# A quarter to a half of a scan's output products on GpSimd instead of VectorE

### Which function is being tuned?

```python
# per batch element: L=2048 positions, 1024 features, DI=2048 inner channels, 16 states
x1 = x + layernorm(mamba(layernorm(x)))
y  = x1 + layernorm(layernorm(x1) @ W[idx] + b[idx])     # idx: argmax of gumbel logits

# mamba: xz = x @ W_in; u = silu(conv4(x half)); dt_in, B, C = split(u @ W_x)
dt = softplus(dt_in @ W_dt + b_dt)
h[l] = exp(dt[l] * A) * h[l-1] + dt[l] * B[l] * u[l]     # 16 states for each channel
yl   = sum_s h[l, s] * C[l, s] + u[l]                    # the product with C
out  = (yl * silu(z)) @ W_out
```

### What was edited?

In the last chunk, groups 0 and 2 of each tile (half of the products) and in chunks 0 to 2 group 0 of tiles 0 to 11 are multiplied by GpSimd: four 128x512 products each, in place, right where the scan wrote them. These scans write to buffers that are idle at the time (`hT` in the last chunk, the unused half of `dtin` in the others) and not to `hl`. That is 32 groups in the last chunk and 36 in the others, of 256. The order in which TensorE adds the groups changes, so that GpSimd's come later, the gate of the last chunk moves one step back, and the tail work between the steps gets new places, late ones in the last chunk above all.

```diff
+PRODS = {0: (0,), 1: (0,), 2: (0,), LASTC: (0, 2)}
...
+        def gp(w):
+            return w % 4 in PRODS.get(w // 64, ()) and (w // 64 == LASTC or w // 4 % NT < 12)
...
+        def home(g):
+            w = g // GW
+            if not gp(w):
+                return hl, (dvi[w] % 2) * GW + g % GW
+            if g // 256 == LASTC:
+                return hT, (g % NS // 8) * GW + g % GW
+            return dtin, (g // 256 + 1) % 2 * 8 + g // NS % 2 * GW + g % GW
...
+        def sum_order(n):
+            c = n // NT
+            if c == LASTC:
+                return ((1, 10), (0, 12), (2, 16), (3, 17)) if n == NC * NT - 1 else ((1, 10), (0, 12), (3, 18), (2, 19))
+            if c in PRODS and n % NT < 12:
+                return ((1, 10), (0, 12), (2, 14), (3, 18))
+            return ((0, 6), (1, 10), (2, 14), (3, 18))
...
+                for what, o in (("out", 3), ("tail1", 13), ("norm1", 15), ("x2", 25 if late else 15),
+                                ("tail2", 30 if late else 22), ("norm2", 33 if late else 24),
+                                ("l2t", 37 if late else 28), ("ffn", 41 if late else 31),
+                                ("empty", 43 if late else 33), ("tail3", 48 if late else 40),
+                                ("norm3", 51 if late else 43), ("store", 55 if late else 47)):
+                    tail_row[(what, G(c, 1 + 3 * lt, 0) + o)] = (c - 1, lt)
...
+        def pool_prod(e, g):
+            c, it, s = cis(g)
+            e.wait_ge(v_ss.sem, v_ss.of("scan", g))
+            if c < LASTC:
+                e.wait_ge(ac_carry.sem, ac_carry.of(lead(g // GW)))
+            if it == 0:
+                e.wait_ge(ac_g.sem, ac_g.of("crep", c, s))
+            e.tensor_tensor(hslot(g), hslot(g), crep[:, s * CH:(s + 1) * CH], ALU.mult).then_inc(
+                po_pr.sem, po_pr.up(g))
...
+            if c in PRODS and c < LASTC and it < 12 and 5 <= s < 9:
+                pool_prod(e, g - 5)
+            if c == LASTC and s in (1, 2, 3, 9, 10, 11, 12):
+                pool_prod(e, g - 1)
             if g - 6 in dt_time and it < 15:
                 pool_dtw(e, dt_time[g - 6])
+            if c == LASTC and s == 5:
+                pool_prod(e, g - 2)
...
-            if g >= GW and s % GW == 0:
+            if g >= GW and s % GW == 0 and not gp(g // GW - 1):
                 v_prod(e, g // GW - 1)
-            if s == GW + 1 and n > 0:
+            if s == (GW + 2 if n > LASTC * NT else GW + 1) and n > 0:
                 v_gate(e, n - 1)
```

More of the change, by code:

```diff
@@ L179, in build_nc @@
         po_cy = sig("po_cy")
+        po_pr = sig("po_pr")
         ac_set = sig("ac_set")
@@ L222, in lead, with hslot @@
             return w * GW + GW - 1
+        def gp(w):
+            return w % 4 in PRODS.get(w // 64, ()) and (w // 64 == LASTC or w // 4 % NT < 12)
+        dv = [w for w in range(NG // GW) if not gp(w)]
+        dvi = {w: i for i, w in enumerate(dv)}
+        pw = [w for w in range(NG // GW) if gp(w)]
+        pwi = {w: i for i, w in enumerate(pw)}
+        def home(g):
[5 more added lines that the diff above has]
+            return dtin, (g // 256 + 1) % 2 * 8 + g // NS % 2 * GW + g % GW
+        def hslot(g):
+            t, q = home(g)
+            return t[:, q * CH:(q + 1) * CH]
+        def sum_order(n):
[5 more added lines that the diff above has]
+            return ((0, 6), (1, 10), (2, 14), (3, 18))
+        sum_time = {n * NS + t: n * 4 + k for n in range(NC * NT) for k, t in sum_order(n)}
+        tail_row = {}
+        for c in range(1, NC):
+            late = c == LASTC
+            for lt in range(4):
+                for what, o in (("out", 3), ("tail1", 13), ("norm1", 15), ("x2", 25 if late else 15),
[4 more added lines that the diff above has]
+                    tail_row[(what, G(c, 1 + 3 * lt, 0) + o)] = (c - 1, lt)
         def tail_set(c, lt):
@@ L394, in sync_between @@
                     sync_ygl(e, c - 1, (it + 1) // 3)
-                if it in (3, 6, 9, 12) and s == 15:
-                    lt = (it - 3) // 3
+                if ("store", g) in tail_row:
+                    lt = tail_row[("store", g)][1]
                     sync_out(e, c - 1, lt)
@@ L616, in pool_between @@
                 pool_lnorm(e, *ln_time[g - 2])
[L617 to L621, removed]
+            if ("norm1", g) in tail_row:
+                pool_norm1(e, *tail_row[("norm1", g)])
+            if ("x2", g) in tail_row:
+                pool_x2(e, *tail_row[("x2", g)])
+            if ("norm2", g) in tail_row:
+                pool_norm2(e, *tail_row[("norm2", g)])
             if s == 4 and n + 2 < NC * NT:
@@ L650, in pool_between @@
                     pool_diag(e, c + 1, s)
[L651 to L654, removed]
+            if ("norm3", g) in tail_row:
+                pool_norm3(e, *tail_row[("norm3", g)])
+                pool_sum(e, *tail_row[("norm3", g)])
         def pool_program(e):
@@ L853, in pe_ysum @@
             w = g // GW
-            o = (g % (2 * GW)) * CH
-            if s == 0 and n >= 1:
+            first = s == sum_order(n)[0][0] * GW
+            if first and n >= 1:
                 e.wait_ge(v_ss.sem, v_ss.of("gate", n - 1))
[L857 to L861, removed]
+            if gp(w):
+                e.wait_ge(po_pr.sem, po_pr.of(g))
+                src = hslot(g)
+            else:
+                if g % GW == 0:
+                    e.wait_ge(v_cm.sem, v_cm.of(w))
+                o = ((dvi[w] % 2) * GW + g % GW) * CH
+                src = hm[:, o:o + CH]
+            e.matmul(psY[:, 0:CH], ident[:], src, start=first, stop=False).then_inc(pe_y.sem, pe_y.up(g))
+            if s == sum_order(n)[-1][0] * GW + GW - 1:
                 e.matmul(psY[:, 0:CH], ident[:], uslot(c, it), start=False, stop=True).then_inc(
@@ L920, in pe_between @@
                 pe_crep(e, c, s + 10)
-            if c > 0 and it in (2, 5, 8, 11) and s in (12, 13):
-                pe_l2t(e, c - 1, (it - 2) // 3, s - 12)
+            for h in range(2):
+                if ("l2t", g - h) in tail_row:
+                    pe_l2t(e, *tail_row[("l2t", g - h)], h)
             if g in dt_time:
@@ L947, in pe_between @@
                 pe_out(e, c - 1, (it - 1) // 3, (s - 3) // 4, (s - 3) % 4 // 2)
[L948 to L951, removed]
+            for h in range(2):
+                if ("ffn", g - 2 * h) in tail_row:
+                    pe_ffn(e, *tail_row[("ffn", g - 2 * h)], h)
         def pe_mask(e):
@@ L988, in tensor_program @@
                     pe_dbu(e, g + NX)
-                if g >= LAG and (g - LAG) % GW == 0:
+                if g in sum_time:
                     for i in range(GW):
-                        pe_ysum(e, g - LAG + i)
+                        pe_ysum(e, sum_time[g] * GW + i)
                 pe_between(e, *cis(g))
-            for g in range(NG - GW, NG):
-                pe_ysum(e, g)
+            for t in (NG, NG + 1):
+                for i in range(GW):
+                    pe_ysum(e, sum_time[t] * GW + i)
             for i in range(6):
@@ L1060, in ac_xp @@
             b = (c % 2) * 8 * CH
+            if c > 0 and d == 0 and c - 1 in PRODS:
+                e.wait_ge(pe_y.sem, pe_y.of(G(c - 1, 11, 3)))
             if c == 0 and d < 4:
@@ L1097, in ac_crep @@
                 w = G(c - 1, 15, s) // GW
-                e.wait_ge(v_cm.sem, v_cm.of(w))
+                if gp(w):
+                    e.wait_ge(po_pr.sem, po_pr.of(lead(w)))
+                else:
+                    e.wait_ge(v_cm.sem, v_cm.of(w))
             e.copy(crep[:, s * CH:(s + 1) * CH], bank_of[key][:, 0:CH]).then_inc(ac_g.sem, ac_emptied(*key))
@@ L1187, in ac_keep @@
             e.wait_ge(v_ss.sem, v_ss.of("scan", g))
-            q = (g - 3) % NHL
-            e.copy(hcol[:, it * 16 + s - 3:it * 16 + s + 1], hl[:, (q + 1) * CH - 1:(q + 4) * CH:CH]).then_inc(
+            t, q = home(g - 3)
+            e.copy(hcol[:, it * 16 + s - 3:it * 16 + s + 1], t[:, (q + 1) * CH - 1:(q + 4) * CH:CH]).then_inc(
                 ac_carry.sem, ac_carry.up(g))
@@ L1211, in ac_between @@
                 ac_crep(e, c, s + 9)
-            if c > 0 and it in (2, 5, 8, 11) and s in (13, 14):
-                ac_l2t(e, c - 1, (it - 2) // 3, s - 13)
+            for h in range(2):
+                if ("l2t", g - 1 - h) in tail_row:
+                    ac_l2t(e, *tail_row[("l2t", g - 1 - h)], h)
             if g < 40 and g % 5 == 4:
@@ L1237, in ac_between @@
                 ac_out(e, c - 1, (it - 1) // 3, (s - 7) // 4)
-            if c > 0 and it in (3, 6, 9, 12) and s in (1, 4):
-                ac_ffn(e, c - 1, (it - 3) // 3, s // 4)
+            for h in range(2):
+                if ("empty", g - 3 * h) in tail_row:
+                    ac_ffn(e, *tail_row[("empty", g - 3 * h)], h)
             if g - 1 in ln_time:
                 ac_rstd(e, v_ln, ln_time[g - 1], (ln_time[g - 1][1] % 2) * 16)
[L1242 to L1247, removed]
+            for k in range(1, 4):
```

(34 more changed lines are left out.)

### What does the profiler show before the change?

How to read it: one execution, slowest core, us unless ns; L and a number is a source line. 1 busy time by engine, 2 the same in 40 slices (tenths; PEclk the granted TensorE clock), 3 DMA queues, 4 the chain that set the end, 5 groups by cost and what they waited for, 6 DMA issues and landing times.

```text
span 1810.4 us, 38027 instructions; the slowest of 8 cores (1797.8 to 1810.4 us)
## 1 busy us (share of the span) xinstructions
PE 1415.5 (78%) x10593; PEld 797.6 (44%) x10593; DVE 1660.3 (92%) x1623; ACT 1340.2 (74%) x2437; POOL 1043.3 (58%) x1075
## 2 busy tenths in 40 slices
PE   5977676778877788787878787888887676787678
PEld 2443343334444444444544444444554444444443
DVE  6467999999999899998999898989999999999996
ACT  5488789898678788888678787787777565566543
POOL 3322588885476877777575878778443444434310
PEclk9988799898989889888989888888988776776687
DMA  9646355665533343452624334343422110210201
GB/s 160 104 79 117 69 93 95 101 104 108 106 65 59 57 88 76 70 105 47 127 39 82 65 68 71 83 75 73 81 52 45 31 47 16 56 42 10 76 4 47
DMA packets 94621, 131.01 MB, mean 72 GB/s; under 512 B 33108, under 2 KB 57940, under 8 KB 94420
## 3 DMA queue, kind: packets, MB, share of 16 engines
q0 software_dynamic: 36528, 73.84, 28.2%
q1 hardware_dynamic: 57892, 54.73, 10.3%
HBM read 179.30 MB, written 23.07 MB: 112 GB/s over the span
## 4 chain that ended last, share of the span: by engine, by line
PE 38%; DVE 21%; issue 15%; ACT 12%; POOL 10%; DMA 2%; DVEq 1%; ACTq 0%; POOLq 0%; SPq 0%
DVE hl L1401 14%; PE psY L859 7%; PE psG L714 7%; PE psX L838 6%; PE psG L767 5%; ACT da L1135 5%; DVE hm L1413 4%; PE psG L730 3%; PE psG L821 3%; DVE st L1304 2%; POOL mb L525 2%; DMA weff<-w_x 2%; POOL l L525 2%; PE psG L779 2%; ACT L1135 1%
## 5 line engine op out<-in xcount | busy, mean ns | idle before, releaser
L1401 DVE TENSOR_TENSOR_SCAN hl<-da,psX 128x512 bf16<-128x512 f32 x1024 | 1177.8, 1200 | 82.0 <-ACT da L1135 40.6
L1135 ACT ACTIVATE da<-dtt,pa 128x512 f32<-128x512 f32 x1024 | 716.7, 720 | 276.4 <-DVE hl L1401 273.9
L838 PE MATMUL psX<-diagB,wT 128*128 128x128 bf16 x4096 | 404.7, 233 | 298.9 <-DVE hl L1401 279.6
L838 PEld LDWEIGHTS psX<-diagB,wT 128*128 128x128 bf16 x4096 | 297.3, 104 | 456.5 <-issue 383.5
L1413 DVE TENSOR_TENSOR hm<-hl,crep 128x2048 bf16<-128x2048 bf16 x256 | 341.3, 1333 | 0.2 <-DVE hl L1401 0.2
L859 PE MATMUL psY<-hm,ident_sb 128*128 128x512 bf16 x1024 | 321.8, 445 | 0.0
L714 PE MATMUL psG<-hT,win 128*128 128x512 bf16 x896 | 247.4, 426 | 0.9 <-ACT zst L1054 0.8
L519 POOL TENSOR_TENSOR cacc<-cacc,lnb 128x512 f32<-128x512 f32 x144 | 202.4, 1406 | 21.4
L478 POOL TENSOR_TENSOR dtt<-dtt,sp 128x512 f32<-128x512 f32 x64 | 91.7, 1433 | 163.8 <-ACT sp L1119 163.5
L516 POOL TENSOR_SCALAR lnb<-craw,wcol 128x512 f32<-128x512 f32 x144 | 128.6, 893 | 79.0 <-ACT tails L1037 69.0
L845 PE MATMUL psX<-cb,ident_sb 128*128 128x1 bf16 x1536 | 153.4, 169 | 4.0 <-POOL cb L504 4.0
(11 more groups left out here) (180 smaller groups left out, 1827.9 us busy)
## 6 DMA issues: line engine op xcount, KB each, us to landing
win<-w_in POOLq DMA_DIRECT2D x112, 256.0 KB, 5.0
wdt<-w_dt POOLq DMA_DIRECT2D x64, 256.0 KB, 4.2
wxr<-w_x POOLq DMA_DIRECT2D x26, 512.0 KB, 5.9
xr<-x SPq DMA_DIRECT2D x20, 512.0 KB, 6.2
d_sz<-zst SPq DMA_DIRECT2D x64, 128.0 KB, 2.4
szl<-d_sz SPq DMA_DIRECT2D x64, 128.0 KB
y<-fb SPq DMA_DIRECT2D x13, 512.0 KB, 3.4
d_yg<-ygs SPq DMA_DIRECT2D x48, 128.0 KB, 2.2
```

The source lines that it names most:

```text
L838: mm = e.matmul(psX[g % NX][:, q * 128:(q + 1) * 128], wT[:, p * CH + q * 128:p * CH + (q + 1) * 128], diagB[:, s * CH + q * 128:s * CH + ...
L1135: e.activation(da[:, b:b + CH], dtt[:, p * CH:(p + 1) * CH], AF.Exp, scale=pa[:, it * 16 + s:it * 16 + s + 1]).then_inc(ac_da.sem, ac_da.u ...
L1401: e.tensor_tensor_scan(hl[:, q * CH:(q + 1) * CH], da[:, b:b + CH], psX[g % NX][:, 0:CH], 0.0, ALU.mult, ALU.add).then_inc(v_ss.sem, v_ss. ...
```

### What were the times without the change?

| | |
|---|---|
| median of 3 runs | 1807.01 us (1802.84 to 1844.73) |
| profiled execution | 1812.05 us, its slowest core spans 1810.4 us |
| VectorE busy | 1660.3 us, 92% |
| TensorE busy | 1415.5 us, 78% |
| ScalarE busy | 1340.2 us, 74% |
| GpSimd busy | 1043.3 us, 58% |

### What was predicted before the run?

VectorE, 96 to 99% busy, was taken to set the pace. Gains of about 30 us in the last chunk, 10 in chunk 0 and 10 in chunks 1 and 2 make 50: 1807 to 1757 us, range 1722 to 1797.

### Did it help?

Change in run time: +3.4%.

The changed kernel takes 1865.53 us (median of 4 runs, 1864.65 to 1869.2), where the kernel before takes 1806.12 in the same comparison: 1.0335 times as long, with an interval of 1.0317 to 1.0353. It is slower by about 59 us. In some executions of any of these kernels the cores of one die run over 1% longer at a lower granted clock; the ratios here, and the 1840 us given further down, are of the other executions alone.

The account below looks back on a forecast made before the run.

Parts of the forecast that it names:

- 91 was the most: Whole kernel: 68 of 256 products leave VectorE at 1.33 us, at most 91 us: 43 last chunk, 48 others.
- Each 1.33 us product taken off VectorE shortens its path directly: All chunks: almost nothing idles ahead of VectorE's products, so each one removed saves its 1.33 us.
- GpSimd paces chunks 1 and 2 as much as VectorE, so 10 of 32 us are won there: Chunks 1 and 2: 4.6 us more per tile nearly fills GpSimd, so 10 of 32 us are won.
- The price of a product: GpSimd: each added 128x512 product costs about 1.16 us, like the diagonal's product; 4.6 us for a group.
- The way to the other side: Chunks 1 and 2: GpSimd overruns 24 tiles by 2 us each, delaying ScalarE's decays; 48 us, about 1815; no separate chance.
- 10 of 16 us won: Chunk 0: of 16 us taken off VectorE, about 10 were counted as gain.
- Collisions of GpSimd's work with VectorE's products: VectorE: a product meeting GpSimd work took 2.17 us, a free one 1.20; counted as a further loss.
- 30 of 43 us: Last chunk: GpSimd's two added groups per tile fit, at over 90% busy, so about 30 of 43 us are won.

### Why was the prediction wrong?

The prediction was 1757 us (1722 to 1797), faster by 50. The kernel became slower by 59: 1865.5 against 1806.1 us.

The main cause is GpSimd's added work in chunks 0 to 2. With all of GpSimd's products left out and everything else as changed, the kernel took 1782.9 us, so they cost 82.6 us, and by the traces all of it in the three chunks where GpSimd also does the convolution (13, 35 and 37 us in the median of the cores). With products in the last chunk alone the kernel took 1804.3 us, 3.5 less than the kernel before in the same comparison. The change is thus a gain of about 25 us, where 91 was the most, and a cost of 83.

- **"Each 1.33 us product taken off VectorE shortens its path directly": this step failed.** It was read from two things, a busy share of 96 to 99% and almost no idle time ahead of the products. Without GpSimd's work the removal of 68 groups took 75 us off VectorE's busy time and put 47 us on its idle time. The waits appeared at the next scan, gate or norm: the one for ScalarE's decays went from 40.6 to 62.8 us. Idle time ahead of one instruction says what that instruction waits for; it doesn't say how much slack the next one has. That a product is also the time in which ScalarE and TensorE refill the four buffers each has ahead of the scans is our reading of these waits; no run tried more buffers. The removal was worth 25 / 68 = 0.37 us for each group, with the change's own new places for other work still in it, one of which cost much in the last chunk (below).

- **"GpSimd paces chunks 1 and 2 as much as VectorE, so 10 of 32 us are won there": the engine was right, the sign wrong.** The price of a product held: it took 1.24 us against the 1.16 estimated. But a queue that is nearly full and served in order didn't end in a draw. What mattered was what stood behind the products in it: the carry from the chunk before (TensorE's wait for it rose from 4.0 to 59.4 us) and the second norm, and TensorE, in order too, held back the driving terms of the scans meanwhile. With the same products placed behind the carry that wait fell to 4.5 us and the kernel to about 1840; but VectorE's wait for the finished sum rose from 11.6 to 41.9, so a better place wins back 25 of the 83 us and not all of it. The way to the other side that the prediction named, an overrun of 2 us in each of 24 tiles, 48 us, has the right size: chunks 1 and 2 lost 57 us, 2.4 for each of those tiles. Its path was another: it was to hold up ScalarE's decays, and VectorE's wait for them rose only from 40.6 to 48.4 us, its wait for TensorE's driving terms behind the carry from 24 to 74. Added to gains elsewhere that didn't come, it was priced at 1815 us, within 2% of the kernel before, and got no chance of its own; slower by over 2% got 6%. Yet the prediction's own sum put GpSimd at 24.6 of 25 us in these tiles, before a single wait.

- **Chunk 0, "10 of 16 us won": wrong in sign too.** It lost 10 us, and leaving out GpSimd's products turned that into a gain of 3 (420 before, 430 after, 417 without them, in the median of the cores). VectorE's busy time in it did not fall at all (387 us before, 389 after), since the products left there went from 1.34 to 1.68 us each, and its wait for ScalarE's decays rose from 26 to 35 us. GpSimd had been busy only 63% of the chunk (263 of 421 us), but from 200 to 400 us, in the midst of the convolution, 75 and 81 us of each 100: the mean of the chunk hid where it was full.

- **Collisions of GpSimd's work with VectorE's products: foreseen, and not the main thing.** The products left on VectorE took 1.55 us each, not 1.33, which ate 41 of the 91 us of its busy time. Yet with one-input operations of about the same length in the products' place, which hold VectorE up much less (its products took 1.41 us each), the kernel still took 1855.8 us, 10 less. The Trainium skill, page "SBUF — State Buffer", section "Who interferes with whom", says that a VectorE instruction with two inputs in SBUF contends with a GpSimd instruction that reads SBUF; by that rule the stretched products were to be expected, and the trace agrees: a product that began among three two-input ones of GpSimd took 3.32 us, a free one 1.20.

- **The last chunk, "30 of 43 us": right in direction, a fifth of the size.** It gained 6 us in the median of the cores (439.3 to 433.4). The 16 us between the slowest cores of the two profiles (449.2 to 433.4) are mostly something else: cores 0 and 1 before the change had a granted TensorE clock of 0.76 in this chunk and took 448 and 449 us, the six others 0.83 to 0.84 and 437 to 439. GpSimd's products are free there, as the prediction said: without them it is 433.3. What was missed is that the change moves the last norm of each output part ahead of the next tile's dt work in GpSimd's queue. There 7.9 us of norm and sum made TensorE wait 3.3 and ScalarE 5.6 us, once in three tiles. With that norm put behind the dt work, and products in the last chunk alone, the chunk took 418.3 us, 21 less than before the change, and the kernel 1788.9 us and not 1804.3. The diff showed the new offsets; the prediction didn't put them beside the dt work's.

- **TensorE's clock** doesn't explain the loss: the mean granted clock of the two profiled cores is 0.861 before and 0.867 after, and the medians of the cores' stages add up to 61 us, against 59 measured. It only made the last chunk's gain look larger on the profiled core.

### What carries over to other kernels?

Before work is moved off the busiest engine, take the work out altogether and time that: here this brought 25 us and not the 91 of the busy time. It is no ceiling, as what else the change moved is timed with it: another place of one norm and its sum brought 15. Work given to an in-order engine is priced by what stands behind it in its queue and who waits for that in order, not by the engine's free share; here an engine at 80% busy in a stretch where it also makes small, urgent results (a carry, a step size) was full. Put long work behind the urgent results, and when places in a queue are moved, check each new place against them. And before a gain is read from one core, set it beside the other cores: a stage of the slowest one can have another clock.

### What did the runs show of the hardware?

VectorE's 128x2048 bf16 product and GpSimd's two-input 128x512 product hold each other up, and for longer than one instruction. Of VectorE's products, the 26 that began during a run of GpSimd's in chunks 0 to 2 took 2.63 us in the mean and up to 5.2, against 1.20 for the 34 that began with GpSimd idle. They waited for the end of the whole run of consecutive GpSimd products: the one that took 3.32 us began at 604.56 us, among three GpSimd products that ended at 606.79, and ended 1.09 us after them. The Trainium skill says in "SBUF — State Buffer", section "Summary: rules for kernel authors", that of a VectorE instruction with two inputs in SBUF and a GpSimd one that reads SBUF, the second to issue fully blocks until the first finishes; up to four instructions in a row kept VectorE out here (5.20 us), so the measurement goes beyond that.

GpSimd's one-input operation in the products' place, which reads SBUF as well, didn't do this: the 32 products of VectorE that began during one of 312 elements took 1.30 us in the mean, and it was the GpSimd operations that were stretched, from 1.39 us at the least to 1.60 in the mean. Here the measurement differs from the page's rule, which holds for any GpSimd instruction that reads SBUF. The number of inputs is not shown to be the reason, though. In the kernel before, VectorE's products that began during a one-input norm step of 3.77 us took 1.20 us in one such step (8 products), 1.60 in another (4) and up to 1.86 in a third (8): stretched at times, but never kept out to its end. Why one kind yields and the other doesn't was not tried.
